# Graph network: lane numbers compared from PSUM, and spare edges with a row for each lane

## The edit

The lane numbers (0 to 127 along the row) are copied once per layer into a PSUM tile `lanes`, and each 128x128 comparison (`hotw` in all three layers, `node` in layer 0) reads them there; `node` becomes four instructions, one for each tile, where it was one for the group. To make room in PSUM, layer 0 keeps one buffer of `ps_r` where it had two, so TensorE waits for ScalarE's read of the one before. The spare records' ROW, which was 0 in every lane, becomes 16 times the lane's number, set by GpSimd.

```diff
@@ spare records @@
-                    e.wait_ge(s_tail, 2)
+                    e.wait_ge(s_tail, 1)
+                    e.wait_ge(s_spread, 1)
                     e.dma_start(recs[E:E + P, :], tail[:, 0:REC]).then_inc(s_tout, 16)
...
+                    e.wait_ge(s_tail, 1)
+                    e.iota(tail[:, ROW:ROW + 1], [[1, 1]], base=0, channel_multiplier=R,
+                           allow_small_or_imprecise_dtypes=True).then_inc(s_spread, 1)
...
                     e.memset(tail[:, :], -1.0).then_inc(s_tail, 1)
-                    e.wait_ge(s_tail, 1)
-                    e.memset(tail[:, ROW:ROW + 1], 0.0).then_inc(s_tail, 1)
@@ relational layers @@
-                    ps_r = [psum(f"ps_r{h}", [P, NR], c=c) for h in range(2)]
+                    ps_r = [psum(f"ps_r{h}", [P, NR], c=c) for h in range(1 if layer == 0 else 2)]
...
+                lanes = psum("lanes", [P, P], c=c)
+                s_lanes = sem("lanes_set", c)
...
-                                ins = e.tensor_scalar(hotw[b % 2][:, k, :], iota[:, 0:P], loc[:, tile], wgt[:, tile],
+                                ins = e.tensor_scalar(hotw[b % 2][:, k, :], lanes[:, :], loc[:, tile], wgt[:, tile],
                                                       ALU.is_equal, ALU.mult)
...
-                                e.tensor_tensor(node[h1][:, :, :], over_groups(iota[:, 0:P], P), over_width(loc[:, tiles], P),
-                                                ALU.is_equal).then_inc(s_node, 1)
+                                for k in range(G):
+                                    ins = e.tensor_scalar(node[h1][:, k, :], lanes[:, :], loc[:, bass.ds(g1 * G + k, 1)], None,
+                                                          ALU.is_equal)
+                                ins.then_inc(s_node, 1)
...
-                                    ins = e.tensor_scalar(hotw[h][:, k, :], iota[:, 0:P], loc[:, bass.ds(g * G + k, 1)],
+                                    ins = e.tensor_scalar(hotw[h][:, k, :], lanes[:, :], loc[:, bass.ds(g * G + k, 1)],
                                                           weight[:, k:k + 1], ALU.is_equal, ALU.mult)
...
+                        e.tensor_copy(lanes[:, :], iota[:, 0:P]).then_inc(s_lanes, 1)
+                        e.wait_ge(s_lanes, 1)
...
-                            wait(e, s_root, g - 1)
-                            e.matmul(ps_r[h][:, :], wr[:, :], hT[h][:, bass.ds(quarter * NR, NR)], start=True, stop=True)
+                            wait(e, s_root, g if len(ps_r) == 1 else g - 1)
+                            e.matmul(ps_r[h % len(ps_r)][:, :], wr[:, :], hT[h][:, bass.ds(quarter * NR, NR)], start=True, stop=True)
```

More of the change, by code:

```diff
@@ L355, in gnn_kernel @@
             s_tail, s_tout = sem("tail_set", c), sem("tail_stored", c)
+            s_spread = sem("tail_rows_set", c)
             mean, var, gap, rstd = (wgt[:, n * NBP:(n + 1) * NBP] for n in range(4))
@@ L438, in _ @@
                     e.dma_start(win[:, :], w_in).then_inc(s_win, 16)
-                    e.wait_ge(s_tail, 2)
+                    e.wait_ge(s_tail, 1)
+                    e.wait_ge(s_spread, 1)
                     e.dma_start(recs[E:E + P, :], tail[:, 0:REC]).then_inc(s_tout, 16)
                     e.dma_start(msgs[E:E + P, :], tail[:, :]).then_inc(s_tout, 16)
-                    e.wait_ge(s_tail, 3)
+                    e.wait_ge(s_tail, 2)
                     def by_group(i, h):
@@ L1825, in second @@
                             settle(e)
-                            e.activation(anext[:, bass.ds(m * P + quarter * NR, NR)], ps_r[h][:, :], ACT.Identity,
+                            e.activation(anext[:, bass.ds(m * P + quarter * NR, NR)], ps_r[h % len(ps_r)][:, :], ACT.Identity,
                                          bias=bl[:, 0:1]).then_inc(s_root, 1)
```

## What the kernel has to compute

```python
def _fast_rgcn_layer(x, src, tgt, edge_type, W_r, root_r, bias_r):
    N, d = x.shape                       # 12500, 128
    R = W_r.shape[0]                     # 16
    seg = tgt * R + edge_type
    agg = segment_sum(x[src], seg, N * R).reshape(N, R, d)
    cnt = segment_sum(ones, seg, N * R).reshape(N, R, 1)
    agg = agg / clip(cnt, 1.0, None)
    return einsum('nrd,rdo->no', agg, W_r) + x @ root_r + bias_r
# three of them, relu between
```

## The kernel as it stood

| | |
|---|---|
| median of 3 runs | 10703.91 us (10701.33 to 10704.11) |
| profiled execution | 10699.42 us, its span 10697.7 us |
| GpSimd busy | 7001.0 us (65%) |
| VectorE busy | 5956.7 us (56%) |
| TensorE busy | 7913.1 us (74%) |
| ScalarE busy | 3710.7 us (35%) |
| gathers L1861 | 5,280, busy 5057.3 us, 2.5 us from issue to landing |
| hotw L1875 / L1884 accumulator adds | 363 ns / 687 ns each |
| granted TensorE clock, whole run | 0.767 |

### One profiled run, no edit

The page is one execution under the profiler, slowest core; times in us unless marked ns, Lnnn a source line. Parts: engine busy times, 40 slices in busy tenths (PEclk is TensorE's granted clock), DMA queues, the critical chain, the costliest instruction groups (busy, mean ns, idle before and its releaser), DMA issues. The chain is left out here.

```text
span 10697.7 us, 240672 instructions
## 1 busy us (share of the span) xinstructions
PE 7913.1 (74%) x43300; PEld 5363.9 (50%) x43301; DVE 5956.7 (56%) x17970; ACT 3710.7 (35%) x11494; POOL 7001.0 (65%) x7295
## 2 busy tenths in 40 slices
PE   2688889888899977777777677777777455555554
PEld 2567667666676445555555444444444333333333
DVE  6877778777897566666666433333333233333332
ACT  4688888888101433333333222222222000000000
POOL 3577777777100057777777577777777577777775
PEclk7799999999999988888888777777777555555555
DMA  7533333332577744444444544444444422221225
GB/s 206 149 75 75 75 75 76 75 75 71 142 188 206 282 134 103 102 102 103 102 102 102 87 106 104 104 105 104 105 104 102 56 52 52 52 52 52 52 52 84
DMA packets 1044477, 1083.81 MB, mean 101 GB/s; under 512 B 470715, under 2 KB 801016, under 8 KB 1031603
## 3 DMA queue, kind: packets, MB, share of 16 engines
q0 software_dynamic: 225280, 456.18, 21.2%
q1 hardware_dynamic: 687892, 559.67, 17.8%
q10 hardware_dynamic: 131231, 67.13, 2.5%
HBM read 566.94 MB, written 521.79 MB: 102 GB/s over the span
## 5 line engine op out<-in xcount | busy, mean ns | idle before, releaser
L1861 POOL DMA_INDIRECT got<-relation_products,idx x5280 | 5057.3, 958 | 1811.4 <-issue 1420.0
L1969 PE MATMUL ps_a<-hotw,got 128*128 128x128 f32 x10560 | 2253.7, 380 | 1913.0 <-DMA got<-relation_products,idx 1643.8
L1969 PEld LDWEIGHTS ps_a<-hotw,got 128*128 128x128 f32 x10560 | 1915.0, 272 | 2426.3 <-issue 2426.3
L1167 POOL DMA_INDIRECT messages_by_src_block<-msg,pos x1760 | 1735.0, 986 | 617.0 <-issue 529.8
L1884 DVE TENSOR_TENSOR acc<-acc,ps_a 128x512 f32 x880 | 604.4, 687 | 1922.5 <-PE ps_a L1969 1917.5
L1958 PE MATMUL ps_y<-wl,hT 128*128 x1760 | 1405.6, 893 | 0.0
L1884 DVE TENSOR_TENSOR acc_odd<-acc_odd,ps_a 128x512 f32 x440 | 302.6, 688 | 1485.5 <-PE ps_a L1969 1478.4
L1875 DVE TENSOR_SCALAR hotw<-iota,loc,wgt 128x128 f32<-128x128 f32 x3520 | 987.2, 363 | 12.0 <-PEq L185 12.0
L1804 ACT ACTIVATE idx<-row 128x8 int32 (+1 forms) x666 | 138.4, 208 | 2176.1 <-PE ps_a L1969 2162.0
L237 PE MATMUL ps_a<-zerob,onesb 1*128 1x512 bf16 x1760 | 814.8, 463 | 94.7 <-issue 69.9
L1823 ACT ACTIVATE yst<-ps_y 128x512 f32<-128x512 f32 x880 | 525.4, 597 | 830.9 <-PE ps_y L1958 585.1
(11 more groups left out here) (261 smaller groups left out, 13388.7 us busy)
## 6 DMA issues: line engine op xcount, KB each, us to landing
relation_products<-yst SPq DMA_DIRECT2D x880, 256.0 KB
relation_products<-yst SPq DMA_DIRECT2D x100, 1024.0 KB, 4.0
got<-relation_products,idx POOLq DMA_INDIRECT x5280, 2.5
rec<-edges_by_dst_block SPq DMA_DIRECT2D x1760, 33.5 KB
msg<-messages_by_src_block SPq DMA_DIRECT2D x880, 64.5 KB, 2.0
msg<-messages_by_src_block ACTq DMA_DIRECT2D x880, 64.5 KB, 2.0
edges_by_dst_block<-rec SPq DMA_DIRECT2D x103, 536.0 KB, 3.6
messages_by_src_block<-msg,pos POOLq DMA_INDIRECT x1760
```

Of the source, the lines that this page charges most:

```text
L1167: e.indirect_dma_start(out=msgs, out_offset=bass.IndirectOffsetOnAxis(ap=pos[h][:, k:k + 1], axis=0), in_=msg[h][:, k, :], in_offset=None, ...
L1861: e.indirect_dma_start(out=got[b % DEEP][:, k, :], out_offset=None, in_=yrows, in_offset=bass.IndirectOffsetOnAxis(ap=idx[b // 2][:, at:at ...
L1969: mm = e.matmul(ps_a[h][:, bass.ds(slot[k], P)], got[b][:, k, :], hotw[h][:, k, :], start=False, stop=True, skip_group_check=True)
```

## On the chip

Run time went down by 1.6%.

| | before | after |
|---|---|---|
| median of 3 runs | 10703.91 us | 10532.5 us (10528.8 to 10535.28) |
| ratio, after to before | | 0.984, 95% interval 0.9818 to 0.9863 |
| profiled span | 10697.7 us | 10533.4 us |
| all gathers of the relational layers, busy | 5057.3 us | 4982.9 us |
| VectorE busy | 5956.7 us | 6449.5 us |

The kernel is 171 us, 1.6%, faster, though VectorE does 493 us more work.

What follows compares the result with a forecast made beforehand. The prediction took GpSimd's row gathers to set the pace of the three relation layers. It summed 30 us (first layer's gathers), 35 us (other two layers) and 48 us (spare rows) to 113 us: 10,590 us, 10,530 to 10,660 in 8 of 10 cases.

Steps and rivals of the forecast that it cites:

- GpSimd sets the pace: Three relation layers: GpSimd issues 1,760 row gathers in each, about 1.31 us apart in the first and 1.25 us in the last.
- the term for the spare rows: End of each layer, where all 128 lanes fetch one row: different rows take back about 16 us each, 48 us in all.
- the delay in the first layer: First layer: building hotw from SBUF lengthens gathers; lane numbers from PSUM are worth 0.035 us times 1,760, 60 us.
- the two terms for the comparisons: Shorter gathers with lane numbers in PSUM: 30 us counted of 60 in the first layer, 35 us in the other two.
- put down 35: Last two layers: hotw from PSUM saves 0.01 us times 3,520 gathers, 35 us, with idle VectorE so that they pay nothing.
- half of layer 0's 60 us would be lost: First layer: VectorE is fuller and PSUM comparisons may be slower, so later hotw loses some of 60 us; 30 counted.
- the single buffer of ps_r would be hidden: Layer 0, TensorE and ScalarE: sharing ps_r should be hidden; no cost was put down for it.

## Afterwards

### Why the prediction was right in direction and short in size

The prediction was 10,590 us, 10,530 to 10,660; the change measured 10,532.5 us, at the edge of that range. 114 us were forecast, 171 came. That GpSimd sets the pace held; the term for the spare rows came out at half of what it was, the delay in the first layer was put down to the wrong instruction, and the two terms for the comparisons come near their measured sum by luck.

**Main cause.** GpSimd's row gathers set the pace of all three relational layers, and two things slowed them or what hangs on them. (1) The spare tiles at each layer's end fetched one table row with all 128 lanes; with only the rows spread the kernel took 10,604.4 us, 95 us less. (2) VectorE's comparisons with lane numbers in SBUF delayed gathers, above all the one that makes `node` in layer 0; with only the comparisons moved to PSUM the kernel took 10,630.9 us, 68 us less. Together that is 163 of the 171 us.

**That GpSimd sets the pace held.** After the change layer 2's 1,760 gathers take 2,196.6 us from first start to last end, 1.248 us apart: 0.94 us each, with the 0.30 us of issue between two. VectorE's 493 us of extra work cost nothing that shows.

**That hotw, the matrix of edge weights, delays the gathers and costs 60 us in layer 0: the wrong culprit, nearly the right size.** The excess of 0.03 us a gather in layer 0 was there, and it went. But most of it came from node, the comparison without weights that layer 0 alone makes, by an instruction with two inputs, both in SBUF. In the trace before, gathers of layer 0 that started under node took 1.129 us (248 of them, 46 us above 0.944 us each), those that started under hotw 0.968 us (409, 10 us). With node built by one instruction the kernel took 10,581.9 us with both its inputs in SBUF and 10,528.4 us with one of them in PSUM: 53 us from that operand alone, with hotw read from PSUM in both. The prediction looked for the delay in layer 2, where node does not exist, and carried what it found there into layer 0. In layers 1 and 2, where hotw is alone, it was worth less than put down: with the rows already spread, hotw from PSUM shortened their gathers from 2,204.4 and 2,205.6 us to 2,196.7 and 2,196.6 us, 17 us for both. The prediction put down 35, from a difference of 0.006 us a gather that it rounded up to 0.01.

The Trainium skill's page "SBUF — State Buffer", section "Who interferes with whom", says that a VectorE instruction with two SBUF inputs contends with a GpSimd instruction that reads SBUF. The trace agrees: a gather, which reads its indices from SBUF, took 1.188 us under node with both inputs in SBUF and 0.944 us with one in PSUM. The same section infers that such an instruction leaves the making of DMA descriptors alone; for these indirect gathers the measurement decides otherwise. For hotw, which has one tensor input, its page "VectorE: DVE Perf Modes", section "Mode 2×_2P", says that such an instruction can read its one tensor through both SBUF read ports, and not from PSUM. That fits hotw's median of 0.342 us from SBUF and 0.402 us from PSUM, and that it and the gathers delay each other from SBUF alone, but no run here took that mode away by itself.

**That half of layer 0's 60 us would be lost, as VectorE finishes hotw later, did not happen.** Layer 0's hotw went from 368 to 404 ns on average and node from one instruction of 686 ns to four of 342, and the gathers of layer 0 still ran at full pace (1,643 in 2,050 us, against 1,602 before). VectorE had idle time to give: before its accumulator adds it stood idle 196 us of a 1,000 us stretch of layer 0 before the change and 93 us after. That the single buffer of ps_r would be hidden fits this full pace, but no run put the second buffer back.

**That different rows take back 16 us a layer, 48 us in all, is the term that was mis-sized: it measured 95 us.** What was read at the end of layer 2 was right as far as it went: the tail behind the last gather shrank by 17 us. The 5 us of short waits of GpSimd just ahead of it were left out. The reading was then multiplied by three, although layers 0 and 1 do more there. They store the next layer's table, ScalarE waits for those stores in order (23.96 and 23.66 us for one), and GpSimd then starved for 17.75 and 23.4 us. With only the rows spread the three layers took 40, 41 and 24 us less in the profiled run. The prediction looked at no end but the last.

Summed by its own steps: 95 us from shorter gathers less 30 for VectorE was 65, against 68 measured. That is luck: the gathers of layers 1 and 2 were put some 18 us too high, and the 30 us for VectorE did not come. For the rows it had 48 us, against 95, and this is why the forecast fell short.

### What to carry to other kernels

Pad indices with different rows: a padding lane costs as much as a real one, and far more if all lanes ask for the same row. Look at the end of every stage that has padding: here the backlog held up the stores on the same DMA engines too. Where GpSimd's gathers set the pace, sort them by what VectorE was doing when each began; here a mean that was 3% too long came mostly from one gather in seven that was a fifth too long. Moving one operand to PSUM then removed the delay, and longer VectorE instructions were no price, as VectorE had idle time.

### What the runs showed of the hardware

- 128 lanes that gather one and the same 512-byte row of HBM landed 14.4 us (median) after issue where others took 2.5 us, with the DMA engines 87% busy at 37 GB/s, where they were 20% busy at 52 GB/s in the middle of the layer (windows of the kernel before: 10,545 to 10,640 and 9,900 to 10,000 us). 128 adjacent rows landed in 2.5 us. The 14.4 us are a backlog: the gather issued at 10,557.5 us landed after 7.9 us and the last one, at 10,614.0 us, after 19.9 us. So these 41 landings stood 1.67 us apart, where gathers are issued 1.25 us apart.

```profile
9900.00:10000.00 100.00, 51.53 (x180) 37.01 (x179) 34.42 (x100) 2.08 (x10) 75.65 (x80) 0.50 0.20 52
10545.00:10640.00 95.00, 37.83 (x133) 27.77 (x133) 22.56 (x64) 1.04 (x5) 49.25 (x52) 0.50 0.87 37
```

- VectorE's two-input instruction with both inputs in SBUF made a gather that began under it longer. With hotw in PSUM, 0.32 us of node were left on average when such a gather began, and the gather took 0.24 us more than 0.944. Node was not itself longer (0.684 us, against 0.683 with one input in PSUM). Accumulator adds, whose second input is in PSUM, delayed none: 0.943 to 0.944 us in all layers.
- From SBUF hotw and the gathers held up each other. In the kernel before hotw took 0.342 us in the median and up to 0.590, and 723 of 5,280 took more than 0.42 us; 703 of these ended between 0.9 and 1.0 us after a gather had begun, as that gather ended. From PSUM none took more than 0.413 us.
- The delays of hotw and node did not add up in layer 0: with the rows spread and hotw from SBUF or from PSUM, and node from SBUF in both, the layer's gathers from the 17th on took 2,231.5 and 2,232.3 us. With hotw in PSUM 221 gathers began under node and took 1.188 us on average, with both in SBUF 310 and 1.102 us. So moving hotw gained nothing in layer 0 as long as node stayed in SBUF. Why the gathers then fall so against node was not tried.
